# Mixing and decay products in row tiles, receptance and decay of one sequence in PSUM, eight additions on GpSimd

### What is the reference?

```python
x = x.reshape(16, 112, 512)                       # 32 heads of 16 channels
for layer in (L0, L1):
    xa = layernorm(x) * ln1_w + ln1_b
    sx = shifted_by_one_token(xa) - xa            # the first token takes the state's row
    xxx = tanh((xa + sx * maa_x) @ maa_w1).reshape(b, l, 5, 32)
    xxx = einsum('blfd,fde->blfe', xxx, maa_w2)   # 5 mixings, 32 rows deep each
    xk, xw, xv, xr, xg = xa + sx * (maa_stack + xxx)
    w = exp(-exp(time_decay + tanh(xw @ td_w1) @ td_w2))   # td_w1: 512x64
    r, k, v, g = xr @ Wr.T, xk @ Wk.T, xv @ Wv.T, silu(xg @ Wg.T)
    for t in tokens:                              # per head, 16x16 state s
        a = k_t[:, None] * v_t[None, :]
        out_t = r_t @ (u * a + s)
        s = a + w_t[:, None] * s
    og = groupnorm(out) * gn_w + gn_b
    x1 = x + (og * g) @ Wo.T
    xc = layernorm(x1) * ln2_w + ln2_b
    sx2 = shifted_by_one_token(xc) - xc
    xk2, xr2 = xc + sx2 * ffn_maa_k, xc + sx2 * ffn_maa_r
    x = x1 + sigmoid(xr2 @ Wfr.T) * (square(relu(xk2 @ Wfk.T)) @ Wfv.T)
```

### Which lines change?

- The five mixing products, which took all 128 rows of `lor` (mostly zeros, with a row of ones for `maa_stack`), are now 64 rows deep. The hidden values stand in `lor` twice, in rows 0 to 63 and 64 to 127; rows 0 to 63 make output channels 0 to 255 and rows 64 to 127 make 256 to 511, and the products alternate between the two row tiles. The decay's second product (64 rows deep before too) is laid out the same way. For the copies, the first low-rank product has three sets of 128 columns instead of two of 96, and the decay's first product has 128 columns instead of 64.
- `maa_stack` is no longer part of the product: VectorE adds it per channel, with four scalar_tensor_tensor instructions of 224 columns per mixing in place of one tensor_tensor of 896.
- A ring tile is ordered by pair before chunk. The decay in PSUM holds one copy (448 columns, one bank) and each tile has two scans of 448 columns. ScalarE copies the receptance of one sequence into another bank of PSUM, which the multiplication reads.
- Eight additions per step (five `mix_add`, `lora_in_add`, `c_key_in`, `c_receptance_in`) go from VectorE to GpSimd, among its key-value products. GpSimd no longer waits for a tile's read of two tiles before.
- The orders of all engines and of the DMA queue are new; in TensorE's slot the last receptance, gate and feed-forward products of a step have moved from the start of the next slot to the end of this one. One slot of GpSimd and the start of one of VectorE are shown; the other order lists are left out.

```diff
@@ -40,11 +40,11 @@
 TX = T + 1
 EPS = 1e-5
 DM, DD, MIX = 32, 64, 5
-ROWS = 3 * DM
+SETS, ROWT = 3, 2 * DM
 
 ORDER = (1, 0, 2, 3, 4)
 
-LN1_W, LN1_B, MAA_X, DECAY = range(4)
+LN1_W, LN1_B, MAA_X, DECAY, MAA = range(5)
 GN_W, GN_B = range(2)
 LN2_W, LN2_B, FFN_K, FFN_R = range(4)
 
...
+        pa = sb("pa", P, MAA + MIX, CH)
         pg = sb("pg", P, 2, CH)
         pc = sb("pc", P, 4, CH)
         u_flat = sb("u", P, CH * BTH * BTH * HC)
         usel = u_flat[:, :].rearrange("p (q n m) -> p q n m", q=CH, n=BTH)
-        LW1, LW2 = 0, CH * 2 * ROWS
-        LTD1 = LW2 + MIX * E
-        LTD2 = LTD1 + CH * DD
-        lora = sb("lora", P, LTD2 + E)
+        LW1, LW2 = 0, CH * SETS * P
+        LTD1 = LW2 + MIX * E // 2
+        LTD2 = LTD1 + CH * P
+        lora = sb("lora", P, LTD2 + E // 2)
         w1 = lora[:, LW1:LW2].rearrange("p (c n) -> p c n", c=CH)
...
+        tdt = v_x[:, 0:N]
         v_bh = sb("v_bh", P, S, TH)
-        ring = sb("ring", P, RING, CH, PAIR, T)
...
 
         ps_w, ps_m, ps_x = psum("ps_w"), psum("ps_m"), psum("ps_x")
-        ps_d = ctx.enter_context(nc.psum_tensor("ps_d", [P, 1024], F32))
-        decay = ps_d[:, 0:W4]
-        decay_jt = decay.rearrange("p (q j t) -> p q j t", q=CH, j=PAIR)
+        ps_d = ctx.enter_context(nc.psum_tensor("ps_d", [P, 512], F32))
+        ps_r = ctx.enter_context(nc.psum_tensor("ps_r", [P, 512], F32))
+        decay, rec_b = ps_d[:, 0:CH * T], ps_r[:, 0:CH * T]
         ps_rku = ps_w[:, 0, HW:HW + TH]
...
@@ -242,11 +242,11 @@
 
         def over_pair(a, b, t0, t1):
 
-            return a[:, :, b, t0:t1].unsqueeze(2).broadcast_to([P, CH, PAIR, t1 - t0])
+            return a[:, :, b, t0:t1].unsqueeze(1).broadcast_to([P, PAIR, CH, t1 - t0])
...
             def load_pa(l):
                 if l:
                     sp.wait_ge(wdec_ready, 2 * LSTEPS * l)
+                    sp.wait_ge(mix_read, MIX * LSTEPS * l)
                 sp.dma_start(pa[:, :, :], par_a[l]).then_inc(pa_in, 16)
 
...
@@ -588,23 +589,151 @@
         @block.gpsimd
         def _(pool):
 
-            for s in range(STEPS):
-                p = parity(s)
-                for i in range(UNITS):
-                    b, jp = i // PER_SEQ, i % PER_SEQ
-                    n = s * UNITS + i
-                    if i == 0:
-                        pool.wait_ge(s0_loaded, 16 * (s + 1))
-                        pool.wait_ge(key_ready, 2 * (s + 1))
-                    if n >= RING:
-                        pool.wait_ge(summed, (n - RING) // 2 + 1)
-                    if n >= 2:
-                        pool.wait_ge(read_done, n - 1)
-                    nc.gpsimd.tensor_copy(tile_of(i)[:, :, :, 0], s0[p][:, :, b, jp * PAIR:(jp + 1) * PAIR]).then_inc(kv_done, 1)
-                    pool.wait_ge(v_rep_in[n % VRING], 16 * CH * (n // VRING + 1))
-                    nc.gpsimd.tensor_tensor(tile_of(i)[:, :, :, 1:T], over_pair(key[p], b, 0, T - 1),
-                                            v_rep[:, n % VRING].rearrange("p q (j t) -> p q j t", t=T)[:, :, :, 0:T - 1],
-                                            ALU.mult).then_inc(kv_done, 1)
+            def kv(s, i):
+
+                b, jp, n = i // PER_SEQ, i % PER_SEQ, s * UNITS + i
+                key_b = over_pair(key[parity(s)], b, 0, T - 1)
+                if i == 0:
+                    pool.wait_ge(s0_loaded, nth(16, s, 16))
+                    pool.wait_ge(key_ready, nth(2, s, 2))
+                if n >= RING:
+                    pool.wait_ge(summed, (n - RING) // 2 + 1)
+                nc.gpsimd.tensor_copy(tile_of(i)[:, :, :, 0], s0[parity(s)][:, :, b, jp * PAIR:(jp + 1) * PAIR].rearrange("p q j -> p j q")).then_inc(kv_done, 1)
+                pool.wait_ge(v_rep_in[n % VRING], 16 * CH * (n // VRING + 1))
+                nc.gpsimd.tensor_tensor(tile_of(i)[:, :, :, 1:T], key_b,
+                                        v_rep[:, n % VRING].rearrange("p q (j t) -> p j q t", t=T)[:, :, :, 0:T - 1],
+                                        ALU.mult).then_inc(kv_done, 1)
+
+            def mix_add(s, n):
+
+                pool.wait_ge(mix_read, nth(MIX, s, n + 1))
+                nc.gpsimd.tensor_tensor(by_seq(xm[n % 2][:, :]), by_seq(xm[n % 2][:, :]), now(xa), ALU.add).then_inc(xm_ready, 1)
+
+            def c_key_in(s):
+
+                pool.wait_ge(xk_parts, nth(1, s, 1))
+                nc.gpsimd.tensor_tensor(xk[:, 0:W4], xk[:, 0:W4], o_ch[:, :], ALU.add).then_inc(xk_ready, 1)
+
+            def c_receptance_in(s):
+                pool.wait_ge(xr_parts, nth(1, s, 1))
+                nc.gpsimd.tensor_tensor(xr[:, :], xr[:, :], xn_c[:, 0:W4], ALU.add).then_inc(xr_ready, 1)
+
+            def lora_in_add(s):
+
+                pool.wait_ge(xx_scaled, nth(1, s, 1))
+                nc.gpsimd.tensor_tensor(by_seq(xx[:, :]), by_seq(xx[:, :]), now(xa), ALU.add).then_inc(xx_ready, 1)
+
...
+            def slot(s):
+
+                do(kv, s - 1, 14)
+                do(kv, s - 1, 15)
+                do(kv, s, 0)
+                do(mix_add, s + 1, 0)
+                do(mix_add, s + 1, 1)
+                do(kv, s, 1)
+                do(c_key_in, s - 2)
+                do(kv, s, 2)
+                do(kv, s, 3)
+                do(mix_add, s + 1, 2)
+                do(kv, s, 4)
+                do(c_receptance_in, s - 2)
+                do(kv, s, 5)
...
@@ -658,9 +787,9 @@
                 pe.wait_ge(xx_ready, nth(1, s, 1))
                 earlier(pe, s, 1, mix_read, MIX, MIX)
                 pe.wait_ge(lora_loaded, 16 * (layer(s) + 1))
-                for m in range(2):
+                for m in range(SETS):
                     for c in range(CH):
-                        mm = nc.tensor.matmul(ps_m[0:ROWS, 0, m * N:(m + 1) * N], w1[:, c, m * ROWS:(m + 1) * ROWS], cols(xx, c),
+                        mm = nc.tensor.matmul(ps_m[:, m // 2, (m % 2) * N:(m % 2 + 1) * N], w1[:, c, m * P:(m + 1) * P], cols(xx, c),
                                               start=(c == 0), stop=(c == CH - 1))
                 mm.then_inc(lora_done, 1)
 
@@ -668,12 +797,13 @@
                 j = ORDER[n]
                 if n == 0:
                     pe.wait_ge(lora_act, nth(1, s, 1))
-                    pe.wait_ge(low_rank_set, 1)
                 else:
                     pe.wait_ge(mix_read, nth(MIX, s, n))
-                for m in range(CH):
-                    mm = nc.tensor.matmul(chunk(ps_m, m), w2[:, j, m * P:(m + 1) * P],
-                                          lor[:, (j // 3) * N:(j // 3 + 1) * N], start=True, stop=True)
+                for m in range(2):
+                    for g in range(2):
+                        rows = slice(g * ROWT, (g + 1) * ROWT)
+                        mm = nc.tensor.matmul(chunk(ps_m, 2 * g + m), w2[rows, j, m * P:(m + 1) * P],
+                                              lor[rows, (j // 2) * N:(j // 2 + 1) * N], start=True, stop=True)
                 mm.then_inc(mix_done, 1)
 
             def decay_mm(s):
@@ -681,13 +811,16 @@
                 pe.wait_ge(xm_ready, nth(MIX, s, 1))
                 hold_x(0, td_act, nth(1, s, 1))
                 for c in range(CH):
-                    mm = nc.tensor.matmul(ps_x[0:DD, 0, 0:N], td1[:, c, :], cols(xm[0], c), start=(c == 0), stop=(c == CH - 1))
+                    mm = nc.tensor.matmul(ps_x[:, 0, 0:N], td1[:, c, :], cols(xm[0], c), start=(c == 0), stop=(c == CH - 1))
                 mm.then_inc(td_done, 1)
                 for h in range(2):
                     hold_x(h, exp_done, nth(2, s, h + 1))
-                    for m in range(2 * h, 2 * h + 2):
-                        mm = nc.tensor.matmul(chunk(ps_x, m), td2[0:DD, m * P:(m + 1) * P], tdt, start=True, stop=True)
-                    mm.then_inc(w_done, 1)
+                for m in range(2):
+                    for h in range(2):
+                        rows = slice(h * DD, (h + 1) * DD)
+                        mm = nc.tensor.matmul(chunk(ps_x, 2 * h + m), td2[rows, m * P:(m + 1) * P], tdt[rows, :], start=True, stop=True)
+                        if m:
+                            mm.then_inc(w_done, 1)
 
...
                         mm = nc.tensor.matmul(ps_w[32 * q:32 * q + 32, kk // 2, (kk % 2) * N:(kk % 2 + 1) * N],
-                                              sel[:, 2 * b + th, :], two[:, :, q, :, th * TH:(th + 1) * TH],
+                                              sel[:, 2 * b + th, :], two[:, :, :, q, th * TH:(th + 1) * TH],
                                               start=(b == 0 and kk % 2 == 0 and th == 0), stop=(b == 1 and th == 1),
                                               skip_group_check=True)
...
@@ -931,11 +1062,6 @@
                 dve.wait_ge(xa_ready, nth(2, s, 2))
                 tt(by_seq(sx[:, :]), xa[:, :, 0:T], xa[:, :, 1:TX], ALU.subtract).then_inc(sx_ready, 1)
 
-            def lora_in_add(s):
-
-                dve.wait_ge(xx_scaled, nth(1, s, 1))
```

(212 more changed lines are left out.)

404 lines of the change are left out of this document (189 added, 215 removed).

### Where does the old version spend its time?

The page is one execution under the profiler, slowest core; times in us unless marked ns, Lnnn a source line. Parts: engine busy times, 40 slices in busy tenths (PEclk is TensorE's granted clock), DMA queues, the critical chain, the costliest instruction groups (busy, mean ns, idle before and its releaser), DMA issues. The chain is left out here.

```text
span 1354.0 us, 20358 instructions
## 1 busy us (share of the span) xinstructions
PE 1255.8 (93%) x7360; PEld 921.2 (68%) x7360; DVE 1238.5 (91%) x1059; ACT 668.2 (49%) x1331; POOL 689.9 (51%) x516
## 2 busy tenths in 40 slices
PE   4999699999999999999999999999999998997766
PEld 3988567686867777676777868677776856674423
DVE  3599999999999999899999999999999998999921
ACT  2433354554646355364646545463555545344443
POOL 0365565655555555555555565555556555566400
PEclk9999799999999999999999999999999998998788
DMA  6486564746456474965647566664646554566310
GB/s 227 127 254 158 152 175 123 192 123 182 131 147 184 135 195 124 276 192 146 188 135 199 162 193 169 180 171 142 185 107 190 139 151 127 159 174 176 93 55 14
DMA packets 256661, 215.06 MB, mean 159 GB/s; under 512 B 107185, under 2 KB 240433, under 8 KB 254257
## 3 DMA queue, kind: packets, MB, share of 16 engines
q1 hardware_dynamic: 204336, 191.75, 50.1%
q10 hardware_dynamic: 52224, 22.02, 6.3%
HBM read 176.99 MB, written 36.70 MB: 158 GB/s over the span
## 5 line engine op out<-in xcount | busy, mean ns | idle before, releaser
L605 POOL TENSOR_TENSOR ring<-key,v_rep 128x888 f32<-128x888 f32 x256 | 545.3, 2130 | 7.9 <-DMA v_rep<-v_chan 7.8
L965 DVE TENSOR_TENSOR_SCAN ring<-ps_d,ring 128x896 f32<-128x896 f32 x256 | 515.5, 2014 | 2.0 <-POOL ring L605 2.0
L603 POOL COPY ring<-s 128x8 f32<-128x8 f32 x256 | 156.0, 609 | 577.1 <-DVE ring L972 472.1
L972 DVE TENSOR_TENSOR ring<-ring,rec 128x896 f32<-128x896 f32 x256 | 286.9, 1121 | 5.2 <-ACT rec L1312 2.3
L675 PE MATMUL ps_m<-lor,lora 128*128 128x224 f32 x640 | 143.9, 369 | 14.2 <-ACT lor L1312 8.0
L675 PEld LDWEIGHTS ps_m<-lor,lora 128*128 128x128 f32 x640 | 118.1, 193 | 37.7 <-ACT lor L1312 15.7
L723 PE MATMUL ps_w<-ring,con 128*32 128x224 f32 x2048 | 121.8, 361 | 14.1 <-DVE ring L972 13.9
L635 PE MATMUL ps_x<-w_o,o_ch 128*112 128x512 f32 x256 | 116.1, 607 | 5.1 <-DVE o_ch L1020 5.1
L626 PE MATMUL ps_x<-xk,w_fk 128*128 128x224 f32 x512 | 104.4, 364 | 13.0 <-DVE xk L1030 13.0
L635 PE MATMUL ps_x<-w_fv,kk 128*112 128x512 f32 x256 | 112.7, 593 | 3.2 <-ACT kk L1312 3.2
L1312 ACT ACT_TABLE_LOAD x81 | 103.9, 1283 | 19.4 <-PE ps_x L635 6.8
(11 more groups left out here) (80 smaller groups left out, 1579.8 us busy)
## 6 DMA issues: line engine op xcount, KB each, us to landing
v_rep<-v_chan SPq DMA_DIRECT2D x1024, 112.0 KB, 2.7
v_chan<-v_x ACTq DMA_DIRECT2D x16, 448.0 KB, 4.8
v_head<-v_x ACTq DMA_DIRECT2D x32, 224.0 KB, 7.0
v_bh<-v_head SPq DMA_DIRECT2D x16, 448.0 KB, 3.7
g_mid<-gate ACTq DMA_DIRECT2D x16, 448.0 KB, 3.0
gate<-g_mid SPq DMA_DIRECT2D x16, 448.0 KB, 3.6
o_head<-o_bh SPq DMA_DIRECT2D x16, 448.0 KB, 3.1
o_ch<-o_head SPq DMA_DIRECT2D x16, 448.0 KB, 4.0
```

The source lines that it names most:

```text
L603: nc.gpsimd.tensor_copy(tile_of(i)[:, :, :, 0], s0[p][:, :, b, jp * PAIR:(jp + 1) * PAIR]).then_inc(kv_done, 1)
L605: nc.gpsimd.tensor_tensor(tile_of(i)[:, :, :, 1:T], over_pair(key[p], b, 0, T - 1), v_rep[:, n % VRING].rearrange("p q (j t) -> p q j t", ...
L965: nc.vector.tensor_tensor_scan(state, decay, state, 0.0, ALU.mult, ALU.add).then_inc(scanned, 1)
L972: tt(tile_of(i), tile_of(i), over_pair(rec[parity(s)], i // PER_SEQ, 0, T), ALU.mult).then_inc(read_done, 1)
```

### How long did it take before?

| what | value |
|---|---|
| time, median of 3 runs | 1359.72 us (1359.62 to 1362.1) |
| the profiled execution's own time | 1355.83 us |
| its span in the trace | 1354.0 us |
| PE busy (matrix products) | 1255.8 us, 93% |
| PEld busy (weight loads, beside PE) | 921.2 us, 68% |
| DVE busy (VectorE) | 1238.5 us, 91% |
| ACT busy (ScalarE) | 668.2 us, 49% |
| POOL busy (GpSimd) | 689.9 us, 51% |
| mean granted TensorE clock | 0.977 of full speed |

### What happened to the run time?

Slower: a run takes 2.7% more time than it did.

The kernel after took 1397.3 us (median of 4 runs, 1392.06 to 1402.46) against 1359.67 us for the kernel before (4 runs, 1356.31 to 1362.1). The ratio is 1.0272, 95% interval 1.0247 to 1.0296: 2.7% slower. The profiled execution took 1392.06 us, its span is 1390.3 us.

What follows compares the result with a forecast made beforehand. The prediction took TensorE as the bound in the middle, with VectorE almost as busy. It summed 1360 - 48 (TensorE's saving over 16 steps) + 8 (opening and closing) to 1320 us, range 1288 to 1365.

Steps and rivals of the forecast that it cites:

- the sum for VectorE: Steady step: eight additions leave, four-part mixing additions and second scans come; net minus 4.6 us a step.
- TensorE stays the bound: Middle of the kernel: TensorE, net minus 3.0 us a step, still sets the time; 16 x 3.0 = 48 us saved.
- the additions: VectorE, each step: eight additions of 1.08 us leave, 8.7 us less.
- the mixing products: VectorE, each step: four parts per mixing add 0.4 us, 2.0 us for five.
- The second scans: VectorE, each step: fixed cost of about 0.13 us for each of 16, 2.1 us more.
- GpSimd's free third: Middle of the kernel: GpSimd has 268 of 600 us free, so eight additions of 2.14 us, 17 us, fit.
- Row tiles: TensorE's mixing and second decay products: two row tiles at once run 1.8 of 2 times faster, saving 4.7 us a step.
- the third set of the low-rank product: TensorE, each step: adds 8 records, 1.7 us.
- The rival named in the prediction: Row tiles do not run together, TensorE gains 1.7 us a step: 1395 us or less; chance of any slowdown over 0.2%: 0.13.
- The ends: Opening and closing: GpSimd's additions about 1 us slower each, some 8 us lost; waits add perhaps 3, earlier output products may offset.

### Why was the prediction wrong?

The prediction was 1320 us (1288 to 1365), and the kernel took 1397.3.

**The cause.** Four VectorE instructions per step that the change did not touch (the group norm's product, the residual addition, the last scaled addition, the bonus product) read two operands from SBUF, and each now mostly stands still while GpSimd executes. They went from 1.1 to 1.3 us each to 2.2 to 3.3 on average, together from 74.6 to 172.1 us of VectorE's busy time. That is 6.1 us a step over the whole kernel, and 7.4 in the four steady steps that were looked at. VectorE was the engine without slack, so the steady step grew from 77.8 to 81.1 us. When the four were given one SBUF operand each, with the second factor or summand left out of the result, and everything else stayed, they took 1.07 to 1.22 us and the kernel 1310 us: the collisions cost 87 us of 1397. The Trainium skill, page "SBUF — State Buffer", section "Who interferes with whom", states that a VectorE instruction with two SBUF inputs contends with a GpSimd instruction that reads SBUF, and that one with at most one such input, outside VectorE's two-port modes, does not. The traces agree: the scans and receptance products, with one operand in PSUM, stayed at 1.07 and 1.08 us.

**The step that failed** was the sum for VectorE, 4.6 us a step less work, and with it the conclusion that TensorE stays the bound. It took every length from the kernel before and asked only which instructions leave and which come; what GpSimd's new work does to the instructions that stay was put at nothing. Without collisions the sum was even too cautious. In the steady steps, counted from one instruction's start to the next one's, the additions gave 8.0 us (forecast 8.7), the mixing products cost 2.1 (2.0), and the receptance products gave 0.4. The second scans cost only 0.7 (2.1): a scan of 448 elements lasts 1.07 us, but what follows it starts 1.01 us after it. That makes 5.6 us less. The collisions of the four took 7.4 back and new idle time 1.7, while the remaining instructions gave 0.2, which makes the 3.3 us from 77.8 to 81.1.

**GpSimd's free third.** It was right that eight additions a step fit on GpSimd: they took 1.93 to 2.10 us each (forecast 2.14), and GpSimd was busy for 853 of 1390 us. GpSimd was no light engine before either: its 256 key-value products (2130 ns each, 545.3 us) were the largest group outside TensorE, larger than VectorE's scans (515.5 us). But its free time had a use. In the kernel before it waited for VectorE's reads of the tiles, so it started mostly behind an instruction of VectorE that already ran, and the collision was GpSimd's to bear: its copies of 8 elements averaged 609 ns, where one that meets nothing takes about 200. The change took that wait away and filled GpSimd with work. The wait alone was worth much: the kernel before without it took 1477 us instead of 1362. Putting it back into the kernel after did not help (1409 us): the stretching fell from 8.8 to 3.2 us a step, but with only two tiles of lead GpSimd's tiles and additions came late, and VectorE's idle time rose from 2.2 to 8.5.

**TensorE.** Right in mechanism, too large in size. Row tiles ran together by a factor of 1.6 for the mixings and 1.7 for the decay, where 1.8 was assumed. At these rates the two give 4.1 us a step instead of 4.7, the third set of the low-rank product costs 24 records at 0.196 us less 16 at 0.199, 1.5 us instead of 1.7, and the net is 2.6 instead of 3.0. Where VectorE was out of the way, in the 1310 us run, the step fell by 2.3 us, from 77.8 to 75.5, and TensorE's busy time by 32 us in all (1255.8 to 1223.8), 2.0 a step. The Trainium skill, page "TensorEngine Tiling (Array Packing)", section "Theoretical Speedup", gives up to 2x for a small dimension of at most 64; the traces show 1.6 and 1.7.

**The clock.** TensorE's granted clock between 400 and 1000 us was 1.00 of full speed in the kernel before, 0.98 in the kernel after and 1.00 again in the 1310 us run. With the same instructions TensorE was busy for 1242.6 us in the kernel after and 1223.8 in the 1310 us run. So the slower clock came and went with the stretched instructions; what it adds to the loss was not measured by itself.

**The rival named in the prediction**, row tiles that do not run together, would have given 1395 us. That is near the measured time and has nothing to do with it: the records cost 0.137 us each, not 0.220.

**The ends.** The forecast lost 8 us in the opening and the closing, because additions that others wait for are slower on GpSimd. The opening became 2.1 us longer (the first step's mean of the group norm began at 133.3 instead of 131.2 us) and the stretch from the last such mean to the end 1.0 us. The 15 steps between took 33 us more, which is nearly all of the loss.

**Whether the row tiles were worth making.** Alone in the kernel before they gave 1395 us: TensorE's busy time fell by 26 us and VectorE's rose by 29, and the step followed VectorE, from 77.8 to 79.3 us. The saving counts only once VectorE's work falls below TensorE's, as in the 1310 us run.

### What carries over to other kernels?

Before moving work to GpSimd, list VectorE's instructions with two SBUF operands and ask which of the two engines will be in the middle of an instruction when each one starts; a free GpSimd is not free for them, and a wait that paces GpSimd against VectorE may be holding such collisions off. A stretched instruction shows no idle time in the profile: compare the mean length of the same instruction between kernels, or its length with another instruction of the same size. An operand in PSUM took the instructions of this kernel out of the contest.

### What did the runs show of the hardware that was not expected?

- An instruction of VectorE can lose twice in a row: the group norm's product began at 716.16 us, during a GpSimd instruction, and GpSimd's next one, which began at 717.57 while VectorE was already standing, also went first; 4.31 us for 1.07 us of work. Ten of the 16 took about 4.3 us. The Trainium skill, page "SBUF — State Buffer", section "SBUF: two separate sides", says that whichever starts first holds the shared ports for its whole instruction. Read by the recorded starts, VectorE should by that rule have gone at 717.6; here the trace shows otherwise, and the measurement stands. What decides it stays open: two more of the 16 took 2.40 and 2.45 us before the same GpSimd instruction, and the bonus product's collisions (2.68 us for 1.08 us of work) end after one GpSimd product, with the GpSimd copy behind it standing instead (1.1 us instead of 0.2).
- A tiny instruction can pay as much as a large one: when GpSimd's wait for the reads was taken out of the kernel before, a VectorE product of 2 elements per partition took 1370 ns on average instead of 161.
- Two scans of 448 elements in place of one of 896 cost 0.7 us a step more for sixteen tiles, 0.04 us per tile.
